# P times V of long cross attentions: blocks of four steps in place of two, six buffers for P in place of four

**Profiler page.** One profiled execution on the slowest core, in us unless ns is written; L12 is line 12 of the kernel. 1 busy time (PEld: TensorE's weight loads), 2 busy tenths in 40 slices (PEclk: granted clock), 3 DMA queues, 4 the chain that ended last, 5 costly groups with the idle time before them and its releaser, 6 DMA issues. The chain is left out here.

```text
span 7918.3 us, 186966 instructions
## 1 busy us (share of the span) xinstructions
PE 6737.5 (85%) x73325; PEld 4011.8 (51%) x73325; DVE 4508.8 (57%) x10642; ACT 3937.2 (50%) x9411; POOL 1276.4 (16%) x890
## 2 busy tenths in 40 slices
PE   7969999997989799999997987787668967777787
PEld 4635555564456355555554445554445534555542
DVE  5758888873456577777753335534436635554532
ACT  4745666662146366666652336632226724454541
POOL 1211111110012223233210002200002202111100
PEclk9989999998999799999998997799559978898996
DMA  0025555540000345555520000042110006666610
GB/s 23 1 61 165 153 153 164 157 122 20 0 11 2 106 135 150 135 152 143 141 64 27 0 6 0 0 159 94 46 36 12 1 3 204 180 188 184 177 36 12
DMA packets 281744, 677.74 MB, mean 86 GB/s; under 512 B 112473, under 2 KB 147798, under 8 KB 274094
## 3 DMA queue, kind: packets, MB, share of 16 engines
q1 hardware_dynamic: 281006, 667.38, 29.1%
HBM read 408.86 MB, written 242.88 MB: 82 GB/s over the span
## 5 line engine op out<-in xcount | busy, mean ns | idle before, releaser
L964 DVE CUSTOM_DVE_ANT_0 s4x_junk<-s4x_ps_ring,s4x_maskb 100x482 f32<-100x482 f32 (+1 forms) x1536 | 931.1, 656 | 377.8 <-PE s4x_ps_ring L697 359.9
L967 DVE TENSOR_REDUCE s1x_seg_max<-s1x_ps_ring 100x1 f32<-100x482 f32 (+1 forms) x1536 | 915.7, 652 | 233.7 <-PE s1x_ps_ring L697 209.5
L887 ACT ACTIVATE s4x_p<-s4x_ps_sc 128x800 f32<-128x800 f32 x768 | 640.9, 836 | 281.1 <-PE s4x_ps_sc L749 274.0
L967 DVE TENSOR_REDUCE s10x_seg_max<-s10x_ps_ring 100x1 f32<-100x482 f32 (+1 forms) x768 | 467.4, 654 | 467.4 <-PE s10x_ps_ring L697 458.1
L887 ACT ACTIVATE s1x_p<-s1x_ps_sc 128x800 f32<-128x800 f32 x768 | 629.6, 836 | 142.4 <-PE s1x_ps_sc L749 136.7
L697 PE MATMUL s1x_ps_ring<-s1x_kst,s1x_qmax 48*100 48x482 bf16 (+1 forms) x1536 | 443.5, 406 | 98.4 <-DVE s1x_seg_max L967 76.0
L697 PE MATMUL s4x_ps_ring<-s4x_kst,s4x_qmax 48*100 48x482 bf16 (+1 forms) x1536 | 375.1, 400 | 25.2 <-DMA s4x_kst<-k_parts 17.9
L741 PE MATMUL s4x_ps_sc<-s4x_maskbT,ident_bf 128*128 128x400 bf16 x1536 | 391.5, 336 | 0.0
L371 DVE TENSOR_TENSOR s5f_hid<-s5f_acted,s5f_ps_wt 128x400 f32<-128x400 f32 x288 | 163.9, 571 | 329.6 <-ACT s5f_acted L348 226.9
L767 PE MATMUL s1x_ps_zps<-s1x_p,s1x_v 128*32 128x100 f32 x12288 | 347.9, 254 | 1.3 <-issue 1.3
L767 PE MATMUL s4x_ps_zps<-s4x_p,s4x_v 128*32 128x100 f32 x12288 | 343.1, 252 | 0.0
(11 more groups left out here) (665 smaller groups left out, 14297.2 us busy)
## 6 DMA issues: line engine op xcount, KB each, us to landing
k_parts<-s1x_k SPq DMA_DIRECT2D x192, 384.0 KB, 5.0
s1x_kst<-k_parts SPq DMA_DIRECT2D x256, 288.0 KB, 5.0
k_parts<-s4x_k SPq DMA_DIRECT2D x192, 384.0 KB, 5.2
s4x_kst<-k_parts SPq DMA_DIRECT2D x256, 288.0 KB, 5.0
k_parts<-s10x_k SPq DMA_DIRECT2D x192, 384.0 KB, 4.1
s10x_kst<-k_parts SPq DMA_DIRECT2D x64, 1152.0 KB, 7.3
s7xa_ctx<-in_ctx SPq DMA_DIRECT2D x32, 768.0 KB, 4.1
s1x_ctx<-in_ctxT SPq DMA_DIRECT2D x32, 722.0 KB, 4.9
```

Source lines behind the costliest of these rows:

```text
L887: nc.scalar.activation(p[g % NP][:, :, :], sc[g % 2][:, :, 0:4 * S], ACT.Exp, scale=scale).then_inc(exp_done, 1)
L964: nc.vector.tensor_tensor_reduce(junk[((3 * pair + sg) * X + x) % 2][:, 0:w], bank[0:S, 0:w], maskb[bj][:, at:at + w], 1.0, -3.0e38, ALU.a ...
L967: nc.vector.tensor_reduce(top, bank[0:S, 0:w], AX.X, ALU.max).then_inc(ring_dve, 1)
```

**Old kernel.**

- time, median of 3 runs: 7911.69 us (7910.71 to 7913.63)
- the profiled execution: time, span: 7920.15 us, 7918.3 us
- s1x, batches (633 to 1800 us): span; PE, DVE, ACT busy: 1167 us; 1072, 925, 808 us
- s4x, batches (2772 to 4116 us): span; PE, DVE, ACT busy: 1344 us; 1338, 947, 847 us
- s10x, batches (6604 to 7584 us): span; PE, DVE, ACT busy: 980 us; 767, 500, 499 us
- granted TensorE clock in the three: 0.99, 1.00, 0.89
- P times V matmuls: 249 ns each, 12288 records in s1x and in s4x, 6144 in s10x
- row maxima of s1x (DVE): 1536 in all, 652 ns each
- exponential (ACT): 836 ns in s1x and s4x, 829 ns in s10x

**Computes.**

```python
Q = split(q @ Wq.T); K = split(k @ Wq.T); V = split(v @ Wq.T)     # q: 32x100x128, k = v = ctx: 32x1444x128
scores = einsum('bhqd,bhkd->bhqk', Q, K) / sqrt(d_k)
attn = softmax(scores, axis=-1)
out = einsum('bhqk,bhkd->bhqd', attn, V)
return merge(out) @ Wo.T
```

**Change tried.** The blocks of P times V are made of four steps, in every fourth step (5, 9, 13, 17, 21 and step 1 of the next batch) and not of two in every second one, and P has six buffers, so that an exponential waits for the P times V of the step six before it and not four before it. It applies to all three stages. The number of products and their operands stay.

```diff
-    NP = 4
+    NP = 6
...
                     scores(b, j, g)
                     if g == 1 and b >= 1:
-                        values(b - 1, 1 - j, NE - 2)
-                        values(b - 1, 1 - j, NE - 1)
-                    elif g % 2 == 1 and g > 1:
-                        values(b, j, g - 3)
-                        values(b, j, g - 2)
+                        for step in range(NE - 4, NE):
+                            values(b - 1, 1 - j, step)
+                    elif g % 4 == 1 and g > 1:
+                        for step in range(g - 5, g - 1):
+                            values(b, j, step)
...
-            values(B - 1, (B - 1) % 2, NE - 2)
-            values(B - 1, (B - 1) % 2, NE - 1)
+            for step in range(NE - 4, NE):
+                values(B - 1, (B - 1) % 2, step)
...
-                    after(act, pv_done, b * NE + g - 3)
+                    after(act, pv_done, b * NE + g - NP + 1)
```

**Outcome.** Run time went up by 3.0%.

The kernel after the change takes 8143.56 us (8122.68 to 8151.38), before 7911.32 us: a ratio of 1.0295, 95% interval 1.0279 to 1.0311. It is slower by 2.95%. The profiled execution took 8122.68 us, 202.5 us more than that of before. All of it lies in the three stages.

| stage | before | after | difference |
|---|---|---|---|
| s1x | 1166.2 us | 1381.8 us | +215.6 us |
| s4x | 1343.1 us | 1373.1 us | +30.0 us |
| s10x | 979.3 us | 936.8 us | -42.5 us |

The account below looks back on a forecast made before the run. The prediction took the matmul engine to set the pace in s4x and VectorE in most steps of s1x. Savings of 38 + 13 + 0 = 51 us, 44 taken after ring waits, gave 7868 us, range 7835 to 7905.

Parts of the forecast that it names:

- A removed block saves 0.20 us in the turn into and out of P times V: All three stages: entering P times V costs 0.09 us and leaving about 0.11 us, so some 0.20 us per removed block.
- these 38 us: s4x: 6 of 12 blocks go in each of 32 batches, 192 x 0.20 = 38 us saved, all on the path.
- for ring waits 7 us are taken off: s4x: of the summed gain of 51 us only 44 us are taken, to allow for ring waits.
- In s1x VectorE runs dry for 0.2 us in half of the blocks: s1x: blocks of four steps leave VectorE dry 0.2 us in about half; the others save 0.20 us, about zero in sum.
- the 20 us that were allowed: s1x: the margin either way around its predicted net effect of about zero.
- s10x (layer 3) gains 13 us: s10x: 3 of 6 blocks go, about one per batch inside waits for transfers, so 64 x 0.20 = 13 us.
- what the wait for ctx hides is given back before the shift: s10x: step 5's block grows inside the ctx wait, hiding 0.7 us a batch; two steps leaving before the shift offset it.
- The way to the slower side that was named: s1x dry by 0.5 us per block, 96 us less 13 us, s4x gain eaten: near 7995 us; chance of slower 0.09.

**Why the prediction was wrong.**

The main cause: with P times V in every fourth step TensorE fell again and again to its half clock in the stage s1x, the cross attention of layer 0. The prediction had not weighed the clock at all. The granted clock of the stage went from 0.99 to 0.86 and its time from 1166 to 1382 us, while the kernel as a whole lost 232 us. With six extra products in ten of its 24 steps a batch, where TensorE waits, the clock came back to 1.00 and the stage to 1233 us, although the same products cost some 34 us in the kernel with blocks of two (1201 us). By these numbers the blocks themselves cost 32 us at full clock and the half clock some 184 of the 216 us; the split is an estimate, as it takes the products' cost to be the same in both kernels. The mean of the clock fits: 0.86 of 1384 us is some 390 us at the half clock, 0.99 of 1167 us some 20 us, and the 370 us between them hold at most 185 us of loss. With six buffers for P alone, and blocks of two, the kernel took 0.9998 of its time before.

- *A removed block saves 0.20 us in the turn into and out of P times V.* Right: 0.22 us by the timeline after.
- *In s4x (layer 1, masked) these 38 us are all on the path, since TensorE alone sets its pace; for ring waits 7 us are taken off.* This step failed. s4x got slower by 30 us at a full clock, although it saved 192 x 0.22 = 42 us: some 72 us of new waits came up. They lie where TensorE fills the ring, the three PSUM banks through which it feeds VectorE: summed from each start to the next, the products for VectorE's maxima take 294 us of the stage before and 370 us after. A share busy of 1338 of 1344 us hid that VectorE was close. The records of the ring's products overlap their neighbours', so short waits for a bank don't show as idle time: before the change two ring products at 3210.90 us reach 0.51 us to the next start with no wait named, where two at 3207.78 us reach 0.30 us. After the change VectorE runs dry behind the blocks for longer, and what it lacks then, TensorE waits for later. The kernel after, VectorE's timeline in s4x behind two blocks (before, 0.65 us stood behind a block of two at 3213.41 and 3216.46 us):

```profile
3322.22 0.66 DVE L964 CUSTOM_DVE_ANT_0 s4x_junk<-s4x_ps_ring,s4x_maskb 100x482 f32<-100x482 f32 x1 [1.33 <-PE s4x_ps_ring L697]
...
3328.85 0.66 DVE L964 CUSTOM_DVE_ANT_0 s4x_junk<-s4x_ps_ring,s4x_maskb 100x482 f32<-100x482 f32 x1 [1.83 <-PE s4x_ps_ring L697]
```

  With each block cut in the middle, so that VectorE is fed there, the ring's products took 329 us: 41 of the 76 us of new waits were gone. Mainly because the cut gives up 25 us of the saved turns, only some 10 of the stage's 30 us came back. The other 35 us of waits were not isolated and stay open.
- *In s1x VectorE runs dry for 0.2 us in half of the blocks, and the sum is about zero.* This step failed by the most. It counted every block at 1.5 us, the time at full clock. There the balance is +32 us, not far outside the 20 us that were allowed. The dry time was too small, too: where a block begins at 1221.10 us, at full clock, VectorE has 1.13 us of reading left, and not the 1.95 us of three banks, and is then idle for 0.83 us. But the dry times also leave TensorE with thin stretches (2.55 of 3.80 us busy behind the products that make the keys), the next block then runs at half clock and lasts 2.52 to 2.83 us, that dries VectorE out again, and so on. Each of the two effects feeds the other: VectorE's idle time before s1x's maxima rose from 234 to 459 us, and fell to 308 us where the extra products held the clock at 1.00; with VectorE fed in the middle of each block the clock rose from 0.86 to 0.96. That VectorE set the pace in most steps of the kernel before was not shown by its row either: 251 waits fall on 768 steps.
- *The clock, which no step weighed.* In s1x the granted clock goes back and forth between 1.00 and 0.50, and the longest wait ahead of the fall shown was 1.09 us. The Trainium skill says in "TensorE: Matmul & The Clock Gate", under "A second HAM failure mode: psum-queue depth-cycling", that a kernel which cycles through PSUM banks can idle so often in short pieces between its groups of products that the gate swings between its two rates. The trace agrees.
- *s10x (layer 3) gains 13 us, as what the wait for ctx hides is given back before the shift.* Right in direction, mis-sized: it gained 42.5 us. TensorE's wait for ctx fell by 44.1 us (147.9 to 103.8), and its wait for the shift rose by only 9.6 us (35.5 to 45.1), so that what was hidden came back only in part. The shift does not follow TensorE's step but ScalarE's queue: from the last part of K, the keys, to the copy of the shift it takes 3.29 us in both kernels. ScalarE before, then after:

```profile
7074.96 0.66 ACT L820 ACTIVATE s10x_k<-s10x_ps_ring,s10x_bias 128x480 f32<-128x480 f32 x1 [1.96 <-PE s10x_ps_ring L704]
...
7078.25 0.23 ACT L834 ACTIVATE s10x_shiftT<-s10x_ps_ring 24x100 bf16<-24x100 bf16 x1
```

```profile
7314.77 0.66 ACT L820 ACTIVATE s10x_k<-s10x_ps_ring,s10x_bias 128x480 f32<-128x480 f32 x1 [1.00 <-PE s10x_ps_ring L704]
...
7318.06 0.23 ACT L834 ACTIVATE s10x_shiftT<-s10x_ps_ring 24x100 bf16<-24x100 bf16 x1
```

  What counts is thus how soon the last of the three units that make K is done after ctx has landed. PE's timeline of these two batches, before and after:

```profile
7066.64 1.95 PE L704 MATMUL s10x_ps_ring<-s10x_ctx,s10x_wk 128*128 128x482 f32 x2 [6.61 <-DMA s10x_ctx<-in_ctxT]
...
7071.87 0.89 PE L767 MATMUL s10x_ps_zps<-s10x_p,s10x_v 128*32 128x100 f32 x32
...
7073.85 1.07 PE L704 MATMUL s10x_ps_ring<-s10x_ctx,s10x_wk 128*128 128x480 f32 x2 [0.34 <-DVE s10x_seg_max L967]
```

```profile
7308.14 1.94 PE L704 MATMUL s10x_ps_ring<-s10x_ctx,s10x_wk 128*128 128x482 f32 x2 [5.43 <-DMA s10x_ctx<-in_ctxT]
...
7313.66 1.07 PE L704 MATMUL s10x_ps_ring<-s10x_ctx,s10x_wk 128*128 128x480 f32 x2 [0.16 <-DVE s10x_seg_max L967]
...
7315.58 1.58 PE L767 MATMUL s10x_ps_zps<-s10x_p,s10x_v 128*32 128x100 f32 x64
```

  The block that stood between the K units now stands behind them, and the stretch from the first to the last unit shrank from 7.21 to 5.52 us. Part of this is the clock again: the second K unit lasts 1.56 us to the next start before, at a granted clock of 0.51, and 0.83 us after, at 0.98. Over the 29 batches that wait for ctx the stretch shrank from 7.11 to 5.73 us in the mean, 29 x 1.38 = 40 us, about the gain. This reading of s10x rests on the traces alone.
- *Range and chances.* The time of 8143.56 us lies far above the range of 7835 to 7905 us, and slower had been given a chance of 0.09. The way to the slower side that was named, a VectorE that runs dry by 0.5 us behind every block of s1x, came to 83 us where 232 us were lost: it had the dry VectorE, but not the clock that falls with it.

**What to carry to other kernels.**

Before work of TensorE is gathered into larger blocks, look at what is left between them. Here the rest was thin and paced by another engine, the clock fell to half, and then the gathered block itself took nearly twice as long (2.83 and not 1.51 us). A reader that is fed through a few banks bounds the length of a block: compare the block, at full and at half clock, with the reading that is still left when the block begins, and not with that of all the banks. And a busy share near 100% of pipelined products is no proof that no other engine sets the pace; measure from start to start.

**What was not expected of the hardware.**

In s1x TensorE fell from 2.4 to 1.2 GHz (granted clock 1.00 to 0.50) with no idle time longer than 1.09 us in the stretch shown, behind 3.80 us in which it was busy for 2.55 us with small products. With six more products of 112 columns in ten of the 24 steps of each batch the granted clock of the stage was 1.00. P times V of four steps took 1.51 us at full and 2.83 us at half clock (from 1242.52 us to the next start at 1245.35 us).
